# A decoder layer's attention stage: the second half of the context's values issued ahead of the first projection instead of behind the transposes of the maxima

### Which function is being tuned?

```python
def attn(x, Wqkv, Wout, bout):            # linear attention
    q, k, v = heads(x @ Wqkv)
    q, k = relu(q), relu(k)
    z = 1 / (q . (sum(k) + EPS) + EPS)
    return merge((q @ (k.T @ v)) * z) @ Wout + bout

def xattn(x, context, mask, Wq, Wk, Wv, Wo):
    q, k, v = heads(x @ Wq), heads(context @ Wk), heads(context @ Wv)
    return merge(softmax(where(mask, q @ k.T / 4, -big)) @ v) @ Wo

x = x + attn(layernorm(x), ...)
x = x + xattn(layernorm(x), ctx_768, ...)
x = x + ffn(layernorm(x), w_gate, w_up, w_down)   # 4-bit weights, 16-bit activations
```

### Which lines change?

In TensorE's program of a pass, the call that computes the second half of the context's values, with its signal `p_v`, moves from behind the transposes of the maxima, where it stood ahead of the wait for `mrow`, to the place behind `shifted_rest` and ahead of the wait for `oT`. The instructions and their operands are the same.

```diff
@@ -1028,8 +1028,6 @@
                     for t in range(NT):
                         last = te.transpose(ps[:, 3, 0:N // 2].bitcast(BF16)[:, t * P:(t + 1) * P], mtile[:, t, :], identb[:])
                     last.then_inc(p_m, 1)
-                if s:
-                    context_values(1).then_inc(p_v, 1)
                 if t_:
                     pe.wait_ge(a_m, b + 1)
                     pe.wait_ge(g_kbd, b + 1)
@@ -1040,6 +1038,7 @@
                 if t_:
                     shifted_rest(b, par)
                 if s:
+                    context_values(1).then_inc(p_v, 1)
                     pe.wait_ge(a_oT, b + 2)
                     project(1, oT, 3, v_oTl, b + 2, p_att)
                 if there(b + 2) and not only(b, -2):
```

### What did one profiled run look like?

How to read it: one execution, slowest core, us unless ns; L and a number is a source line. 1 busy time by engine, 2 the same in 40 slices (tenths; PEclk the granted TensorE clock), 3 DMA queues, 4 the chain that set the end, 5 groups by cost and what they waited for, 6 DMA issues and landing times. The chain is left out here.

```text
span 2553.6 us, 58227 instructions
## 1 busy us (share of the span) xinstructions
PE 2470.8 (97%) x19514; PEld 1777.7 (70%) x19514; DVE 1985.8 (78%) x3601; ACT 1232.9 (48%) x1934; POOL 803.0 (31%) x1339
## 2 busy tenths in 40 slices
PE   4999999999999999999999979999999899989999
PEld 3888888888888888888888844444444344438888
DVE  5777777777777777777777778888999999986665
ACT  2444443444443444443444447776888744443332
POOL 3444434344434344434344402221555500000000
PEclk9999999999999999999999989999999999999999
DMA  3111111111111111111111037775888889999996
GB/s 96 33 35 40 40 36 40 36 35 40 40 36 40 36 35 40 40 36 40 36 35 40 31 107 263 263 264 221 275 290 286 283 310 306 307 319 341 331 332 253
DMA packets 169870, 361.47 MB, mean 142 GB/s; under 512 B 22315, under 2 KB 62827, under 8 KB 169835
## 3 DMA queue, kind: packets, MB, share of 16 engines
q1 hardware_dynamic: 144139, 290.75, 34.2%
q10 hardware_dynamic: 25696, 70.27, 6.9%
HBM read 184.79 MB, written 176.16 MB: 141 GB/s over the span
## 5 line engine op out<-in xcount | busy, mean ns | idle before, releaser
L1737 PE MATMUL ps<-R,wh 128*128 (+1 forms) x2304 | 699.3, 381 | 7.7 <-DVE R L1430 4.2
L1737 PE MATMUL ps<-R,wl 128*128 (+1 forms) x1152 | 438.6, 381 | 0.0
L1737 PEld LDWEIGHTS ps<-R,wh 128*128 128x128 f16 x2304 | 226.1, 98 | 303.5 <-issue 24.3
L1812 PE MATMUL ps<-wh,R 128*128 128x256 f16 x1536 | 253.7, 274 | 3.7 <-DVE R L1592 3.7
L988 PEld LDWEIGHTS ps<-V,expT 128*128 128x128 f32 x2048 | 249.9, 191 | 0.0
L988 PE MATMUL ps<-V,expT 128*128 128x34 f32 x2048 | 249.8, 267 | 0.0
L780 ACT ACTIVATE expT<-ps 128x512 f32<-128x512 f32 x320 | 170.3, 608 | 99.5 <-PE ps L924 99.0
L1812 PE MATMUL ps<-wl,R 128*128 128x256 f16 x768 | 210.3, 274 | 0.0
L1737 PEld LDWEIGHTS ps<-R,wl 128*128 128x128 f16 x1152 | 113.1, 98 | 128.9 <-issue 1.9
L588 DVE TENSOR_REDUCE mtile<-ps 128x16 bf16<-128x1280 f32 x128 | 191.0, 1492 | 11.7 <-PE ps L901 11.7
L355 POOL TENSOR_TENSOR ve<-mv,epst 128x2 f32<-128x2 f32 x192 | 38.4, 200 | 483.9 <-DVE mv L493 483.9
(11 more groups left out here) (232 smaller groups left out, 5609.2 us busy)
## 6 DMA issues: line engine op xcount, KB each, us to landing
gate_scratch<-gs ACTq DMA_DIRECT2D x96, 512.0 KB, 3.0
product_scratch<-gs SPq DMA_DIRECT2D x96, 512.0 KB, 4.3
R<-product_scratch SPq DMA_DIRECT2D x96, 512.0 KB, 6.5
gf<-gate_scratch SPq DMA_DIRECT2D x48, 512.0 KB, 4.7
gs<-gate_scratch SPq DMA_DIRECT2D x48, 512.0 KB, 4.6
level_scratch<-gz SPq DMA_DIRECT2D x96, 256.0 KB, 3.1
xf<-level_scratch SPq DMA_DIRECT2D x96, 256.0 KB, 3.5
xin<-in_x SPq DMA_DIRECT2D x64, 256.0 KB, 2.6
```

The source lines that it names most:

```text
L1737: last = te.matmul(o, lhs[:, w, col:col + P], tokens(n, k, part), start=(k == 0 and q == 0), stop=(k == KC - 1 and q == 2))
L1812: last = te.matmul(o, lhs[par][:, c0:c0 + P], rhs[:, 2, w0:w0 + D], start=(k == 0 and q == 0), stop=(k == FT - 1 and q == 2))
```

### How long did it take before?

| what | value |
|---|---|
| time, median of 3 runs | 2554.56 us (2554.37 to 2554.63) |
| profiled execution, its own time | 2555.39 us |
| its span | 2553.6 us |
| TensorE matmul, busy | 2470.8 us, 97% of the span |
| TensorE weight load, busy | 1777.7 us, 70% |
| VectorE, busy | 1985.8 us, 78% |
| ScalarE, busy | 1232.9 us, 48% |
| GpSimd, busy | 803.0 us, 31% |
| mean granted TensorE clock | 0.991 of full speed |

### Faster or slower?

Change in run time: +0.49%.

| | before | after |
|---|---|---|
| time, median of 5 runs | 2554.47 us | 2567.16 us |
| lowest and highest | 2553.91 to 2554.63 us | 2565.76 to 2567.53 us |
| profiled execution, its own time | 2555.39 us | 2567.16 us |
| its span | 2553.6 us | 2565.4 us |
| PE, busy | 2470.8 us, 97% | 2456.9 us, 96% |

The kernel became slower by 12.7 us: ratio 1.0049, 95% interval 1.0034 to 1.0063. TensorE executes the same 19514 matmuls.

A forecast was written before the change was run, and what follows sets the result against it. TensorE was taken to bound the attention stage: 0.51 us more pause at the old place less 0.27 us at the new gives +0.24, about +0.21 us; 63 x 0.21 = 13 us, so 2567.5 us, range 2558 to 2573 us.

The forecast's parts named there:

- TensorE's pauses set the pass: Attention stage, about 22.4 us a batch: TensorE is the bound, so the change is worth its effect on TensorE's summed pauses.
- the two short gaps: Near the moved code in TensorE's program: pauses of 0.14 us ahead of the first shifted product and 0.27 us in the projection.
- The exposed copy: Old place, ahead of the shifted products: without the block TensorE pauses 0.65 us instead of 0.14 us, 0.51 us more.
- The vanished wait: New place, ahead of the projection: the block's 0.87 us of work removes the wait for oT's low part, minus 0.27 us.
- The sum of a pass: Per batch, 0.51 - 0.27 = +0.24 us, or about +0.21 us if the shifted product starts a little sooner.
- the wide reading: Per-batch sum of +0.24 us, with the first shifted product at 805.87, after the copy's end at 805.80.
- The number of passes: Attention loop of 64 batches: 63 hold both halves, 63 x 0.21 = 13 us, with nothing later in the batch absorbing it.
- The way to the other side: Weight-load idles of 0.33 and 0.38 us fully real, block costing 0.62 us: 2549 us; faster by over 0.2% had chance 0.04.

### Why was the prediction right?

The main cause of the measured +12.7 us: the moved block had filled a time in which TensorE otherwise stands still. ScalarE's copy of the transposed maxima keeps TensorE from the products that subtract them (the shifted products) for 0.64 us whether or not there is other work. So the block, the second half of the context's values, cost a pass only the 0.37 us by which it delayed them further. At its new place it takes 0.87 us and covers a wait of only 0.27 us. What shows it: with the block left out of the old place and put nowhere, the kernel took 2531.23 us, 0.37 us a pass less for some 0.9 us of work; with it computed at both places 2590.87 us, 0.59 us a pass more (the kernel before, measured beside them, took 2554.52 us); and with the wait for the copy put behind the 12 products that do not need it, the changed kernel fell from 2567.16 to 2547.62 us, while the kernel before stayed at 2554.12 us. With only half of the block moved the kernel took 2541.34 us against 2553.01 us of the kernel before, so half the move gained time where the whole move lost it.

Point by point:

- **TensorE's pauses set the pass.** The prediction counted only them. It held: a pass in the middle of the stage went from 22.51 to 22.72 us, and in five further kernels it changed by what their work and pauses sum to, from -0.37 to +0.59 us, and by nothing where no pause changed. Of the two short gaps that the prediction gave to waits only the one at the projection is a wait; the other, ahead of the shifted products, stays when their wait for the copy is moved away.
- **The exposed copy.** Forecast: the first shifted product starts 0.05 to 0.10 us behind the copy's end, after a pause of 0.65 us instead of 0.14 us. Measured: it starts 0.06 us behind the copy's end, after a pause of 0.64 us. The pause before was 0.10 us and not 0.14 us, as the block took 0.92 us there and not the 0.87 us of its twin, the first half. The two errors nearly cancel: from the transposes to the products the time went from 1.12 to 0.75 us, 0.37 us less, as the forecast's figures also give (0.87 - 0.51 = 0.36 us).
- **The vanished wait.** Forecast: the 0.27 us in which TensorE waits for VectorE's low part of `oT`, four matmuls into the first projection, vanish. Measured: from the projection's start to its low part 0.70 us before, 0.43 us after, and the wait for VectorE's `oT` no longer appears among the waits of the middle of the stage, where it had 13.8 us for the weight loads.
- **The sum of a pass.** Forecast +0.24 us, and +0.21 us "if the shifted product starts a little sooner", which gave the time; measured +0.21 us. That condition made only 0.01 us of the difference: the product started 0.06 us behind the copy, where the wide reading had 0.07 us. Of the other 0.02 us, one half is rounding, and the other is the first matmul behind the wait that vanished, which took 0.12 us before (809.29 to 809.41) and takes 0.11 us now. So the mechanism is right, and the choice of 0.21 over 0.24 was in part luck.
- **The number of passes.** Forecast: 63 passes with the full loss, 13 us, and nothing later that would absorb it. Measured, from the starts of the copies of the maxima, one in each pass: 58 intervals in the middle are 0.21 us longer each, 12.3 us; the first two and the last two of the 62 together add 0.25 us. The second interval is 22.81 us before and 22.79 us after, and the last but one of the stage 22.79 and 22.80 us; they kept about 22.8 us with the block left out as well, though not with it computed twice (23.10 us). So something else limits these passes. They are those in which VectorE also prepares the quantised weights (two instructions of 1.0 us each in the trace), but no run took that work away, so this is not shown.
- **How near the number came.** The forecast of 2567.5 us lies 0.3 us from the measured 2567.16 us, which is closer than its terms bear out. In the two profiles the stage's 62 intervals give 12.5 us; the first copy starts 0.88 us later after the change (63.51 against 62.63 us), and what follows the last but one copy is 1.6 us shorter, so that these spans differ by 11.8 us. No run ties either of the two to the change: over seven kernels the first copy starts anywhere from 61.59 to 64.15 us, and 19 executions of the kernel before lie between 2550.76 and 2556.93 us.
- **The way to the other side.** The prediction named a gain of 0.09 us a pass, 2549 us, if the two idle times of the weight loads, 0.33 and 0.38 us, were fully real and the block cost 0.62 us. They are not: a weight load runs ahead of its matmul while nothing holds TensorE back, by 0.11 us for an f16 one (816.76 and 816.87 in the changed kernel), so an idle time between loads overstates TensorE's pause. The 0.38 us of the loads were 0.27 us of the matmuls, and of the 0.33 us only 0.10 us were a pause, which the kernel before kept when its wait for the copy was moved out of the way. The block cost 0.92 us at the old place and 0.87 us at the new one.

The busy time of TensorE in the profile tells none of this, and would mislead: PE's busy time fell from 2470.8 to 2456.9 us while the span grew by 11.8 us. A matmul's record lasts until its modelled end, 0.27 to 0.38 us for one that follows its neighbour at 0.11 to 0.22 us, so short pauses are covered by the record ahead of them. They show in the starts of the records.

Most of the 1.6 us by which the end is shorter is most likely no effect of the change. The last interval between copies lasts 21.45 us in the profile of before and 19.85 us after. The busy times by stretch differ in the third figure from the end, the granted clock; before:

```profile
1470.00:1474.00 4.00, 3.91 (x21) 3.07 (x22) 2.01 (x4) 0.86 (x3) 0.00 (x0) 0.57 0.01 4
```

and nearly the same stretch of work after:

```profile
1483.00:1487.00 4.00, 3.27 (x28) 2.74 (x28) 3.29 (x6) 1.60 (x3) 0.00 (x0) 1.00 0.02 4
```

A mean of 0.57 is a stretch mostly at the lower level, 1.2 of 2.4 GHz. At 0.57 for 4 us TensorE loses some 1.7 us against the full clock, about what the interval is longer. In both kernels TensorE had waited 0.71 us for VectorE's `o` near the start of the stretch. With only the wait for the copy moved back, the kernel before took 20.03 us for this interval, so the old place of the block alone does not bring the low clock. What does stays open.

### What carries over to other kernels?

Where one engine bounds a loop, independent work is nearly free as long as it fills a wait of that engine, and it costs its full length beyond that: before moving such a block, compare each place by the length of the wait that stands there with nothing in it, not by the wait that is visible with the block in place (0.64 us against a visible 0.10 us here). A block longer than each wait can be cut: half in each wait made this kernel 0.5% faster (2541.34 against 2553.01 us), where the whole block in the shorter wait made it 0.5% slower. And a wait placed ahead of a group can often stand behind those members of the group that do not need it.

### What did the hardware show beyond the expected?

TensorE pauses for about 0.1 us when it goes over between matmuls that use 128 rows and those that use 32. With the wait for the copy put behind the 12 products in the changed kernel nothing holds the first of them back, and yet they start at 800.50, where the two transposes begin at 800.30 and take 0.11 us together (as 805.11 to 805.22 shows in the kernel before), so that TensorE is free at about 800.41. The change of element type is not it: from the f32 block to the bf16 transposes, both with 128 rows, it goes over without a pause (0.87 us for four matmuls of 0.22 us). On the way back to 128 rows, in the kernel after, the loads of the `otok` transposes show it in every pass:

```profile
814.10 0.10 PEld L924 LDWEIGHTS ps<-mrow,AUG 32*128 32x128 bf16 x4
...
814.41 0.42 PEld L893 LDWEIGHTS ps<-ident,otok 128*128 128x128 f32 x4 [0.21 <-issue]
```

The Trainium skill, "TensorEngine Tiling (Array Packing)", section "Key Properties", says that a change of the tiling mode drains the TensorE; the trace agrees, with some 0.1 us for each change. This also accounts for the pause ahead of the shifted products in the kernel before (806.14 to 806.23): the profile names no engine for it, and moving the wait for the copy left it as it was, at 0.33 us between the loads. In the changed kernel this pause lies inside the wait for the copy.
